# A state-space and attention kernel: the stage ahead of the scan on four shared PSUM pairs, softplus computed in place, dt maximum by its own instruction

**Trace summary.** One profiled execution on the slowest core, in us unless ns is written; L12 is line 12 of the kernel. 1 busy time (PEld: TensorE's weight loads), 2 busy tenths in 40 slices (PEclk: granted clock), 3 DMA queues, 4 the chain that ended last, 5 costly groups with the idle time before them and its releaser, 6 DMA issues.

```text
span 860.2 us, 25961 instructions
## 1 busy us (share of the span) xinstructions
PE 720.5 (84%) x11728; PEld 461.2 (54%) x11728; DVE 627.7 (73%) x471; ACT 430.0 (50%) x765; POOL 511.4 (59%) x201
## 2 busy tenths in 40 slices
PE   3797659656999799999999999797769878888998
PEld 1343324225899689887898897343323334323543
DVE  5692990245899798899899999136999996498522
ACT  1345245444878677678777773012533344544022
POOL 2011430252899788889889998210887996799000
PEclk9899688956999999999999999899989998999999
DMA  5000210018103611232321000500685883678101
GB/s 173 0 1 3 73 50 0 27 50 199 34 20 92 134 53 28 78 101 61 117 66 41 16 17 16 160 0 1 148 183 121 180 187 79 144 168 192 53 1 49
DMA packets 35970, 67.10 MB, mean 78 GB/s; under 512 B 15204, under 2 KB 16228, under 8 KB 35860
## 3 DMA queue, kind: packets, MB, share of 16 engines
q1 hardware_dynamic: 34900, 65.09, 30.6%
q10 hardware_dynamic: 960, 0.35, 0.2%
HBM read 28.91 MB, written 6.42 MB: 41 GB/s over the span
## 4 chain that ended last, share of the span: by engine, by line
PE 55%; DVE 21%; POOL 11%; ACT 6%; issue 4%; DMA 2%; SPq 0%; DVEq 0%; POOLq 0%; ACTq 0%
PE PS L938 18%; DVE PS L1377 8%; PE PS L840 5%; PE PS L1107 4%; POOL X L429 4%; PE PS L958 4%; PE PS L1040 3%; POOL WIN L429 3%; PE PS L981 3%; POOL arena L429 2%; PE PS L868 2%; PE PS L805 2%; PE PS L849 2%; PE PS L1052 2%; PE PS L1063 2%
## 5 line engine op out<-in xcount | busy, mean ns | idle before, releaser
L429 POOL TENSOR_TENSOR X<-X,spare 128x2048 f32<-128x2048 f32 x32 | 146.8, 4589 | 33.7 <-ACT mid L654 23.4
L938 PE MATMUL PS<-mid,arena 128*32 128x128 f32 x4096 | 136.6, 275 | 9.1 <-issue 8.2
L938 PE MATMUL PS<-APROD,arena 128*32 128x128 f32 x2048 | 133.2, 279 | 3.7 <-issue 3.4
L938 PE MATMUL PS<-WPR,arena 128*32 128x128 f32 x2048 | 133.2, 279 | 3.1 <-issue 1.3
L938 PEld LDWEIGHTS PS<-mid,arena 128*32 128x32 f32 x4096 | 120.6, 111 | 23.3 <-issue 14.8
L938 PEld LDWEIGHTS PS<-WPR,arena 128*32 128x32 f32 x2048 | 115.3, 112 | 15.0 <-issue 6.8
L938 PEld LDWEIGHTS PS<-APROD,arena 128*32 128x32 f32 x2048 | 114.0, 113 | 6.2 <-issue 5.9
L643 ACT ACTIVATE arena<-arena,small 128x512 f32<-128x512 f32 (+1 forms) x150 | 99.6, 712 | 25.9 <-DVE X L1267 12.3
L1377 DVE SCALAR_TENSOR_TENSOR PS<-arena,DW,PS 128x1024 f32<-128x1024 f32 x76 | 97.9, 1289 | 2.4
L429 POOL TENSOR_TENSOR WIN<-WIN,spare 128x2048 f32<-128x2048 f32 x16 | 73.4, 4587 | 9.3 <-DVE WIN L1267 7.5
L429 POOL TENSOR_TENSOR arena<-arena,spare 128x2048 f32<-128x2048 f32 x16 | 73.4, 4589 | 8.4 <-ACT mid L654 4.4
(11 more groups left out here) (172 smaller groups left out, 1410.0 us busy)
## 6 DMA issues: line engine op xcount, KB each, us to landing
arena<-arena SPq DMA_DIRECT2D x192, 153.0 KB, 3.4
arena<-dt_rows SPq DMA_DIRECT2D x56, 256.0 KB, 4.2
X<-in_x SPq DMA_DIRECT2D x4, 1024.0 KB, 7.9
dt_rows<-arena SPq DMA_DIRECT2D x8, 512.0 KB, 2.6
spare<-c_rows SPq DMA_DIRECT2D x64, 64.0 KB, 2.2
mid<-dt_rows SPq DMA_DIRECT2D x8, 256.0 KB, 3.3
out<-X SPq DMA_DIRECT2D x4, 512.0 KB, 2.6
WIN<-in_win SPq DMA_DIRECT2D x1, 1024.0 KB, 10.3
```

The lines of the kernel that those rows point to most:

```text
L429: pool.tensor_tensor(HB[s % 4], HB[s % 4], CROW[:, k % 2:k % 2 + 1, :].broadcast_to([P, QN, HALF]), ALU.mult).then_inc(S["g_rd"], 1)
L938: mm = pe.matmul(PS[32 * n:32 * n + 32, 4 + i, j * P:(j + 1) * P], DXT[:, DT_ * b + g, 4 * h + j, 32 * i:32 * i + 32], DIAGB[k % 2][n][:, ...
```

**Starting point.**

- time, median of 3 runs: 860.94 us (860.31 to 867.2)
- the profiled execution, its own time: 862.0 us
- its span: 860.2 us
- busy: PE, DVE, ACT, POOL: 84%, 73%, 50%, 59%
- 38.8 to 140.0 us: PE, DVE, ACT, POOL busy: 77.08, 69.81, 47.18, 23.20 us of 101.20
- 140.0 to 216.2 us: the same: 50.01, 27.41, 32.72, 21.99 us of 76.20
- 216.2 to 680.0 us: the same: 418.65, 391.48, 273.85, 359.88 us of 463.80
- granted TensorE clock in these three: 0.84, 0.76, 0.97

**Reference program.**

```python
def step1(x, ...):                        # x: (2, 256, 32, 32); L = 1024 pixels, 512 inner channels, 16 states
    xs = clamp(layernorm(clamp(_gn(x))))  # (B, L, 256)
    xin, z = split(xs @ in_proj_w.T)      # 512 channels each
    xc = silu(causal_conv4(xin) + conv_b) # 4 taps per channel along L
    dt, Bm, Cm = split(xc @ x_proj_w.T)   # 16 + 16 + 16
    dt = softplus(dt @ dt_proj_w.T + dt_proj_b)
    A = -exp(A_log)
    # for t in L: h = exp(dt_t * A) * h + (dt_t * xc_t) * Bm_t ;  y_t = sum_n h * Cm_t
    y = (scan(...) + xc * D) * silu(z)
    return clamp(layernorm(clamp(y @ out_proj_w.T)))
x = x + step1(x)
x = x + attention(_gn(x))    # qkv, 5x5 depthwise, linear attention, projection; not touched
```

**Change tried.** The middle stage is written anew; head, scan steps and attention keep their instructions.

- All four PSUM pairs are shared by the tiles of the stage, in a fixed sequence of users for each pair (PAIR_USERS); each user waits for the one before it on its pair (freed).
- The x tile stays in PSUM. The last tap with the bias goes straight into XC, by ScalarE for three tiles and by VectorE for five; VectorE adds the three other taps out of PSUM, over shifted slices of XC. XIN is gone.
- Softplus works in place in the PSUM pair: ScalarE writes Relu into the dt tile, then Abs and Exp in place, then Ln into LNB; VectorE rounds and sums in PSUM and adds the result to the dt tile. The largest dt of each channel is still a tensor_reduce.
- x_proj writes the two halves of the pixels to partitions 0 to 47 and 64 to 111 of one bank; dt_proj and the B transposition read from there with 64 rows. Two gates (tiles 4 and 5) are copied to SBUF by VectorE ahead of their Silu.
- dt tiles of the first image are stored and loaded back for the scan one by one; each has its own semaphore. The waits at the head of the scan are replaced by single ones: the transposed copies of tiles 4 to 7, and the half-way rates with their copy (LATE), are issued within the first scan steps.
- The three engines' orders are written out. Table loads of ScalarE are by hand in two places before, three after.

```diff
-        UM1 = mid[:, 19456:20480]
-
-
-        DT = view(arena, 0, NG, L)
+
...
         DXT = view(arena, 8192, NG, BLK, P)
-        LNB = view(arena, 14336, 2, L)
+        LNB = view(arena, 18432, 2, L)
+        DXB = view(mid, 16384, 2, L)
...
+        PAIR_USERS = ("x3 z0 x6 x7 xd1 V4 V7 tr4 tr6 y0".split(),
+                      "x2 x5 V1 tr0 tr1 V5 tr2 tr3 tr5 tr7 halves0 y1".split(),
+                      "x1 xd0 z1 z2 z3 V3 V6 z7 u0".split(),
+                      "x0 x4 V0 V2 z4 z5 rates0 z6 u1".split())
+        LEFT_BY_HEAD = (("ln_lnv", 2), ("ln_lnv", 1), ("ln_cent", B * CT), ("ln_cent", CT))
+
+        FIRST_BY_SCALAR = (0, 1, 2)
+        COPIED = (4, 5)
+
+        def pair_of(what, i):
+            return next(k for k, users in enumerate(PAIR_USERS) if f"{what}{i}" in users)
+
+        def freed(what, i):
+
+            k = pair_of(what, i)
+            at = PAIR_USERS[k].index(f"{what}{i}")
+            if at == 0:
+                name, value = LEFT_BY_HEAD[k]
+                return S[name], value
+            last = PAIR_USERS[k][at - 1]
+            n = int(last[-1])
+            name, value = {"x": ("c1_rd", n + 1), "z": ("zc_rd", COPIED.index(n) + 1) if n in COPIED else ("sz_rd", n + 1), "xd": ("bt_rd", n + 1),
+                           "V": ("dt_rd", n + 1), "tr": ("dxt_rd", n + 1), "rates": ("quad_rd", 1), "halves": ("quad_rd", 2)}[last[:-1]]
+            return S[name], value
+
+        def tile_pair(what, i):
+            return pair(pair_of(what, i))
+
+        def conv_partials(e):
+
+            return sum(KC - 2 if k in FIRST_BY_SCALAR else KC - 1 for k in range(e))
...
                 for n in range(QN):
                     load_dt(0, g, n)
+
+            store_c(0)
+            store_dt(0)
+            sp.wait_ge(S["c_st"], 32)
+            load_c(0)
+            load_c(1)
+            first_dt(0)
+            store_dt(1)
+            first_dt(1)
+            store_c(1)
+            for e in range(2, NG):
+                store_dt(e)
+
+            for g in (2, 3):
+                for e in (2 * g, 2 * g + 1):
+                    sp.wait_ge(dt_st[e], 16)
+                sp.wait_ge(S["dx_rd"], 2 * g + 2)
+                sp.wait_ge(S["a0_rd"], 2 * g + 2)
+                sp.wait_ge(S["dtmax_rd"], 2 * g + 2)
+                first_dt(g)
+            sp.wait_ge(S["c_st"], 32 * B)
 
 
...
                 pool.wait_ge(S["dt_rd"], e + 1)
-                pool.tensor_tensor(LNB[:, e % 2], DT[:, e], XC[:, e], ALU.mult).then_inc(S["dx_rd"], 1)
+                if e >= 2:
+                    pool.wait_ge(S["dxt_ps"], e - 1)
+                pool.tensor_tensor(DXB[:, e % 2], dt(e), XC[:, e], ALU.mult).then_inc(S["dx_rd"], 1)
 
             correct(0)
-            for e in range(NG):
-                times_x(e)
-                if e + 1 < NG:
-                    correct(e + 1)
+            times_x(0)
+            correct(1)
...
+            def first_tap(e):
+                m = e % DT_
                 act.wait_ge(S["xi_ps"], e + 1)
-                if e >= 3:
-                    act.wait_ge(S["c1_rd"], e - 2)
-                act.activation(XIN[:, e % 3, KC - 1:KC - 1 + L], pair(in_pair(b, "x", m)), ACT.Copy).then_inc(S["xin_rd"], 1)
-
-            def silu_conv(b, m):
-                e = DT_ * b + m
+                act.activation(XC[:, e], tile_pair("x", e), ACT.Identity, bias=CB[:, m:m + 1], scale=CW[:, m, KC - 1:KC]).then_inc(S["c0_rd"], 1)
+
...
+            def silu_gate(e):
+                if e in COPIED:
+                    act.wait_ge(S["zc_rd"], COPIED.index(e) + 1)
+                    act.activation(SZ[:, e], SZ[:, e], ACT.Silu).then_inc(S["sz_rd"], 1)
+                else:
+                    act.wait_ge(S["zi_ps"], e + 1)
+                    act.activation(SZ[:, e], tile_pair("z", e), ACT.Silu).then_inc(S["sz_rd"], 1)
...
-                act.activation(XDB[0:XD, b], pair(2)[0:XD, :], ACT.Copy).then_inc(S["xd_rd"], 1)
+                for c in range(2):
+                    rows = slice(64 * c, 64 * c + XD)
+                    act.activation(XDB[rows, b], bank(pair_of("xd", b), 0)[rows, :], ACT.Copy).then_inc(S["xd_rd"], 1)
...
-
-            def softplus(e):
+                act.activation(BT[:, b].rearrange("p (c j) n -> p c (j n)", c=2), tile_pair("xd", b).rearrange("p (c n) -> p c n", c=2)[:, :, 0:4 * NS], ACT.Copy).then_inc(S["bt_rd"], 1)
+
+            def positive(e):
+
                 act.wait_ge(S["v_ps"], e + 1)
-                if e >= 2:
-                    act.wait_ge(S["dt_rd"], e - 1)
-                act.activation(E[:, e % 2], pair(2 + e % 2), ACT.Abs).then_inc(S["sp_abs"], 1)
+                act.activation(dt(e), tile_pair("V", e), ACT.Relu).then_inc(S["sp_relu"], 1)
+
+            def absolute(e):
+                act.wait_ge(S["sp_relu"], e + 1)
+                act.activation(tile_pair("V", e), tile_pair("V", e), ACT.Abs).then_inc(S["sp_abs"], 1)
+
+            def exponential(e):
                 act.wait_ge(S["sp_abs"], e + 1)
-                act.activation(E[:, e % 2], E[:, e % 2], ACT.Exp, scale=-1.0).then_inc(S["sp_exp"], 1)
+                act.activation(tile_pair("V", e), tile_pair("V", e), ACT.Exp, scale=-1.0).then_inc(S["sp_exp"], 1)
+
+            def logarithm(e):
                 act.wait_ge(S["sp_exp"], e + 1)
                 if e >= 2:
-                    act.wait_ge(S["dxt_ps"], e - 1)
-                act.activation(LNB[:, e % 2], E[:, e % 2], ACT.Ln, bias=1.0).then_inc(S["sp_ln"], 1)
+                    act.wait_ge(S["sp_sum"], e - 1)
+                act.activation(LNB[:, e % 2], tile_pair("V", e), ACT.Ln, bias=1.0).then_inc(S["sp_ln"], 1)
...
             def diagonals(k, n):
                 b, h, nq, _g = step_of(DT_ * k)
+                if nq == h == 0:
+                    act.wait_ge(S["bt_rd"], b + 1)
+                if k == 1:
+                    act.wait_ge(S["dxt_ps" if n < 2 else "sp_corr"], NG)
...
+            first_tap(0)
+            first_tap(1)
+            first_tap(2)
+            silu_conv(0)
+            silu_conv(1)
+            silu_conv(2)
+            silu_conv(3)
+            take_xdbl(0)
+            silu_conv(4)
+            silu_gate(0)
+            take_bt(0)
+            diagonals(0, 0)
+            positive(0)
+            absolute(0)
+            silu_conv(5)
             act.preload_act_table_set(LN_EXP)
-            take_xdbl(0)
-            softplus(0)
-            take_bt(0)
-            take_x(1, 0)
-            softplus(1)
-            take_x(1, 1)
+            exponential(0)
+            positive(1)
+            logarithm(0)
+            absolute(1)
+            exponential(1)
+            logarithm(1)
+            silu_gate(1)
+            silu_gate(2)
+            positive(2)
+            silu_conv(6)
+            absolute(2)
+            silu_conv(7)
+            silu_gate(3)
+            act.preload_act_table_set(LN_EXP)
+            exponential(2)
+            positive(3)
+            logarithm(2)
+            absolute(3)
             take_dxt(0)
-            softplus(2)
-            take_x(1, 2)
+            take_xdbl(1)
+            exponential(3)
+            take_bt(1)
+            logarithm(3)
             take_dxt(1)
-            softplus(3)
-            take_x(1, 3)
+            positive(4)
+            absolute(4)
+            positive(5)
+            exponential(4)
+            absolute(5)
+            logarithm(4)
+            exponential(5)
+            logarithm(5)
+            positive(6)
+            half_way(0)
+            absolute(6)
+            half_way(1)
+            exponential(6)
+            diagonals(0, 1)
+            logarithm(6)
+            diagonals(0, 2)
+            positive(7)
+            half_way(2)
+            absolute(7)
+            half_way(3)
+            exponential(7)
+            take_rates()
+            logarithm(7)
+            diagonals(0, 3)
+            silu_gate(4)
             take_dxt(2)
-            for n in range(QN):
-                diagonals(0, n)
-            take_dxt(3)
-            half_way(0)
-            silu_conv(1, 0)
-            silu_conv(1, 1)
-            silu_gate(0, 2)
-            silu_conv(1, 2)
-            silu_gate(0, 3)
-            silu_conv(1, 3)
-            for m in range(DT_):
-                silu_gate(1, m)
+            silu_gate(5)
+            silu_gate(6)
+            silu_gate(7)
             act.preload_act_table_set(LN_EXP)
-            take_xdbl(1)
-            softplus(4)
-            take_bt(1)
-            softplus(5)
-            take_dxt(4)
-            softplus(6)
-            take_dxt(5)
-            softplus(7)
-            take_dxt(6)
-            take_dxt(7)
-            half_way(1)
 
...
+                if q < 3:
+                    act.wait_ge(*((S["sp_sum"], NG - 1), (S["sp_sum"], NG), (S["dxt_ps"], NG - 1))[q])
...
+
+            half_way(4)
+            half_way(5)
+            decay(0)
+            take_dxt(3)
+            take_dxt(4)
+            half_way(6)
```

(270 more changed lines are left out.)

199 lines of the change are left out of this document (72 added, 127 removed).

**Forecast.** It took the stage before the scan as a chain of handovers with no engine the bound, VectorE becoming it after the change; 861 - 69 + 8 = 800, said as 802 us, between 788 and 822.

**Effect.** The edit saved 7.4% of the run time.

| | before | after |
|---|---|---|
| time, median | 864.07 us (4 runs, 860.31 to 868.99) | 802.01 us (4 runs, 795.76 to 802.61) |
| ratio, 95% interval | 1 | 0.9264 (0.9226 to 0.9302) |
| profiled execution, its span | 862.0, 860.2 us | 802.61, 800.8 us |
| first scan instruction starts | 205.9 us | 141.8 us |
| last scan instruction starts | 535.1 us | 473.2 us |

A forecast was written before the change was run, and what follows sets the result against it.

The forecast's parts named there:

- No engine is the bound, VectorE becomes it.: Stage between head and scan: VectorE busy 97 of 177 us, TensorE 127, ScalarE 80; with images overlapping, VectorE becomes the bound.
- VectorE has 83 us of work from 45 us on, gaps of 19, first scan at 147.: New middle stage: taps 33 us, first taps 6, softplus 39, gates and rates 5; with gaps, first scan 69 us earlier.
- the 24 taps: Convolution on VectorE in the new middle stage: 24 taps of 1.3 to 1.45 us, about 33 us.
- The gaps' sum: VectorE's gaps, 19 us: GpSimd's 2.46 us correction in most tiles, ScalarE's passes and table loads, TensorE's matmuls and pair waits.
- The first scan of before is at 216.2 us.: Old kernel: the stage between head and scan lasts from 38.8 us to the first scan at 216.2, 177 us.
- About 8 us are given back in the first scan steps.: First scan steps: four transposes with copies, half-way rates and late dt loads now lie there, costing about 8 us.
- Steady scan and attention keep their pace.: After the opening scan steps: the steady scan and the attention run as fast as before, no change in time.
- The sum, 861 less 69 plus 8 is 800, said as 802.: Whole kernel: 861 us, less 69 for the earlier first scan, plus 8 given back, is 800; forecast 802.
- The other side: Middle stage: pairs wait for their users' dt, it serialises as before, 69 us go, near 870 us; slower: 0.01.

**Why the time fell by 62 us, and how the prediction read it.**

**The main cause.** The stage ahead of the scan was not bound by any engine; it was a chain of handovers in which the second image waited for the first. The change lets the two overlap and so fills VectorE: between the first x projection and the first scan its idle time fell from 76.6 to 17.5 us, its busy time only from 90.5 to 86.0, and the first scan came 64.1 us earlier (205.9 to 141.8 us). 47.3 of the 76.6 us were waits for ScalarE's part of softplus, 34.8 of them in one piece between the two images' softplus; in the changed kernel these waits are 0.6 us. Of the 64.1 us, 29.8 were gained up to the last convolution tap, 23.0 from there to the softplus of the second image, 6.1 in that softplus, and 5.3 in front of the scan.

**What the experiments show of it.**
- That the second image passes the first: with its x_proj and B transposition, and the copies of both, put back behind the first image's last dt, the new kernel took 816.6 us (ratio to before 0.9404 instead of 0.9264), its first scan came 15.4 us later, and VectorE's long queue of work made up for none of it.
- That the scan starts in pieces: with all transposed copies, all rates and all stored dt waited for again, 809.8 us (0.9366); the first scan 12.9 us later, the last 6.6.
- The parts carried to the old kernel, with two PSUM pairs for the projections and two for the rest, gave little: one block of z projections moved 0.9861, the order of the new kernel as far as it was carried over 0.9894, x_proj and dt_proj in halves 0.9935, that order and the halves 0.9829. With the order alone the last tap came 21.6 us earlier, the second image's softplus only 7.9, and in its trace the first scan came no earlier (206.6 us against 205.9).
- Room alone, without the order, gave nothing: the last transposed copies moved to the idle pairs, 0.9989. A second rounding buffer with rounding one tile ahead on top, 1.0021: on two pairs that order closes a longer ring, 9.2 us a tile instead of 8.05, because dt_proj of tile 6 waits for the dt of tile 4, and the dt of tile 5 for the rounding of tile 6.

So neither order nor room alone gave more than 1.4%, and undoing two parts of the new kernel took back 15.4 and 12.9 of its 64.1 us at the first scan. That order and shared pairs pay only together is argued from this and not shown. The old kernel with the new order had more against it than its pairs: its x_proj pair was free at 133.3 us, but 16 z projections (9.8 us) still stood ahead of x_proj, and with the gates behind the last dt and the old waits at the scan's head another 7 us were lost in front of the scan. The new kernel on two and two pairs was not tried, and neither was the old one with both order and scan head. How much of the rest belongs to the pairs, how much to reading x out of PSUM, how much to the second rounding buffer and how much to the clock (0.81 granted in the stage before, 0.92 after) was not separated.

**The steps of the prediction.**
- "No engine is the bound, VectorE becomes it." The first half is right, the second in part. With the eight reductions for the largest dt cut to one column (9.7 us of VectorE) the new kernel took 794.7 us, 7.3 less, but its first scan came only 3.4 us earlier, and VectorE's idle time in the stage rose from 17.5 to 24.3 us. TensorE was busy for 90.7 of the new stage's 103.5 us, VectorE for 86.0; what less work on TensorE would give was not tried.
- "VectorE has 83 us of work from 45 us on, gaps of 19, first scan at 147." From 44.9 us on it was busy for 80.8 and idle for 16.1, and the scan began at 141.8. 5.2 us too late: the terms were each near, a little too large (the 24 taps took 30.7 us and not 33). The gaps' sum was near, but not what they were said to be. The full wait of 2.5 us for GpSimd's correction stood at three of the eight tiles and not at most of them, 9.4 us in all; waits for ScalarE's softplus passes were 0.6 us; 2.7 us went to one x projection and 2.0 to the first decay.
- "The first scan of before is at 216.2 us." Wrong, by 10.3 us. That row of the chain was the fourth scan instruction; the chain ran through TensorE up to there, and the first began at 205.9. The stage lasted 167 us and not 177, so the earlier start was 64.1 us and not 69.
- "About 8 us are given back in the first scan steps." Wrong: nothing was given back there. The first scan starts 64.1 us earlier and the thirteenth 64.6 (238.9 to 174.3), though the transposes, their copies and half-way rates lie between them. The opening steps waited before as well: VectorE idled 3.44 us ahead of its fourth scan, and the first four took 10.3 us from start to start, against 9.1 in the changed kernel.
- "Steady scan and attention keep their pace." Nearly. The last scan starts 61.9 us earlier (535.1 to 473.2), so 2.2 us are lost over the scan, most of it in its last third, and another 2.5 behind it, in code that did not change. That is in one trace of each; the changed kernel's own runs differ by more (795.8 to 802.6 us), and no cause is given.
- The sum, 861 less 69 plus 8 is 800, said as 802. That it met the measured 802.0 so closely is luck: the earlier start was 4.9 us too large, and the 8 us given back stood for 4.7 that were lost elsewhere. 64.1 less 2.2 less 2.5 is 59.4 us, the difference of the two spans; the medians differ by 62.1, since the kernel before has a median of 864.1 us with its fourth run, and not 861.
- Not in the prediction at all: the halves. Dt_proj of a tile fell from 1.98 to 1.13 us at the full clock, x_proj of an image from 7.07 to 3.64. On the old kernel they were worth 0.65%.

**The other side.** The feared serialisation, each pair waiting for its user's dt, is real: it is what rounding one tile ahead ran into on two pairs. On four pairs VectorE's waits for GpSimd's correction were 9.4 us in all.

**What to carry to other kernels.**

Where several tiles pass through the same short stages on four engines, look at the busiest engine's idle time in that stage and ask which tile it could have worked on: the order of issue and the number of PSUM buffers must allow it together, since here an order that rounded one tile ahead on two pairs only closed a longer ring (9.2 us a tile instead of 8.05). Date a stage's end by the instruction itself, in a list of its engine, and not by its first row in the chain. Give a late wait to each first user and not to the loop's head.

**What the hardware showed.**

- **Halves side by side.** Sixteen x_proj matmuls, 48 columns wide, took 7.07 us one after another and 3.64 us when the halves of the pixels went to partitions 0 to 47 and 64 to 111; four dt_proj matmuls took 1.98 us with 128 rows, and 1.13 us with 64 rows for each half. The Trainium skill, "TensorEngine Tiling (Array Packing)", Theoretical Speedup, gives up to 2 times for a dimension of at most 64. The trace agrees: 1.94 and 1.75 times.
- **The clock after a pause.** With TensorE idle for 7.12 us, at a granted clock of 0.50 (1.2 of 2.4 GHz), the sixteen x_proj matmuls in halves that followed took 6.60 us at 0.55, and 3.85 us in the kernel that kept TensorE at work, at 1.00. The clock had fallen before that pause: it was 1.00 up to 96.5 us, 0.62 over the 3.0 us in which TensorE then stood still, and 0.50 while it made two transposed copies with a gap between them. In the old softplus tail (four matmuls of dt_proj between pauses) the granted clock was 0.50 as well, and they took 3.75 us instead of 1.98. The Trainium skill, "TensorE: Matmul & The Clock Gate", What's actually happening, says that the throttled state is the default and activity releases it; the traces agree.
- **A small VectorE instruction beside GpSimd.** The same 128x64 operation on the rates took 0.23 us for the first image and 2.40 us for the second, and it ended within 0.1 us of GpSimd's product. Timeline of the changed kernel, VectorE and then GpSimd:

```profile
113.22 0.23 DVE L1394 SCALAR_TENSOR_TENSOR small<-DTMAX,small 128x64 f32<-128x64 f32 x1
...
137.40 2.40 DVE L1394 SCALAR_TENSOR_TENSOR small<-DTMAX,small 128x64 f32<-128x64 f32 x1
```
```profile
137.35 2.37 POOL L457 TENSOR_TENSOR mid<-arena,mid 128x1024 f32<-128x1024 f32 x1 [1.85 <-PE PS L995]
```

  It lies in front of the half-way rates and the first decay. Rounding out of SBUF took 0.69 us alone and 1.87 us beside a GpSimd product; out of PSUM, as in the changed kernel, it took 1.22 us in either case. That GpSimd holds VectorE back there is read from these coincidences, and was not tested by itself.
